# Inverting softmax sums in a 112x8 layout through device memory, with new engine orders

### What does this kernel compute?

```python
Q = (query @ Wq.T + bq).reshape(B, Sq, N_HEADS, D_K).transpose(0, 2, 1, 3)
K = (key_value @ Wk.T + bk).reshape(B, Skv, N_HEADS, D_K).transpose(0, 2, 1, 3)
V = (key_value @ Wv.T + bv).reshape(B, Skv, N_HEADS, D_K).transpose(0, 2, 1, 3)
attn = softmax(einsum('bhqd,bhkd->bhqk', Q, K) / sqrt(D_K))
context = einsum('bhqk,bhkd->bhqd', attn, V).transpose(0, 2, 1, 3).reshape(B, Sq, 512)
x = context @ W_o.T + b_o + query
return (x - mean(x)) / sqrt(var(x) + 1e-5) * gamma + beta
```

### Which lines change?

The four transfers of the E step that spread a unit's sums over 128 partitions (each sum to 32 of them) are replaced. The 896 sums of a unit go to a tile `sums` of 112 partitions by 8 numbers (step E0, beside the two transfers of the products, which stay). VectorE inverts them there in one instruction (N0, in place of N0 and N1, which worked on 128 x 112 each). SyncE waits for that and stores the 896 inverses to a tensor in device memory (E1), waits for the store to land, and reads them back, each to 32 partitions (E2). The multiplication by the inverse (N3) waits for this read; the addition of the high and low products (N2) waits for the two product transfers alone. The tables of steps of all five engines are written anew. The matmuls and the other operations stay as they are.

```diff
@@ -46,30 +30,30 @@
 
 LAG = 3
 PE_STEPS = table(
-    "X0 Y9 X1 M1 V0 S0 X2 X3 Y10 Y11 S1 V1 Y0 S2 Y1 X4 K0 S3 X5 K1 M0 X6 Y2 Y3 S4 X7 T0 Q Y4 T1 Y5 X8 X9 S5 V2 X10 S6 Y6 Y7 Y8 S7 X11",
-    "X0 Y9 V0 M1 X1 V1 S0 Y10 X2 Y11 X3 S1 Y0 X4 K0 S2 Y1 X5 Y2 X6 S3 Q M0 K1 Y3 X7 S4 Y4 X8 V2 S5 X9 Y5 Y6 X10 S6 Y7 X11 Y8 S7",
-    "Y9 X0 V0 Y10 X1 M1 V1 X2 Y11 S0 X3 Y0 X4 Y1 S1 K0 X5 S2 K1 S3 Y2 X6 Q M0 X7 Y3 Y4 S4 V2 X8 S5 Y5 X9 Y6 X10 S6 Y7 Y8 X11 S7",
-    "V0 X0 X1 M1 Y9 V1 X2 S0 Y10 Y11 Y0 S1 X3 K0 X4 X5 S2 Y1 K1 S3 V2 X6 M0 X7 Y2 Y3 Q S4 O0 X8 X9 Y4 Y5 S5 O1 S6 X10 X11 Y6 Y7 S7 Y8")
+    "Y9 M1 X0 V0 X1 S0 Y10 X2 Y11 X3 S1 V1 X4 Y0 S2 K0 X5 Y1 S3 K1 Y2 M0 T0 X6 Y3 X7 S4 Q Y4 X8 S5 Y5 V2 X9 Y6 S6 Y7 T1 X10 X11 Y8 S7",
+    "V0 X0 M1 V1 X1 Y9 S0 X2 Y10 Y11 X3 S1 K0 X4 Y0 S2 X5 Y1 Y2 X6 S3 Q M0 K1 Y3 X7 S4 Y4 X8 Y5 X9 S5 V2 S6 Y6 X10 X11 Y7 S7 Y8",
+    "Y9 X0 V0 X1 M1 V1 X2 S0 Y10 Y11 X3 K0 S1 X4 Y0 X5 Y1 S2 K1 X6 S3 Y2 Y3 X7 Y4 M0 Q S4 X8 V2 S5 Y5 X9 X10 Y6 S6 Y7 X11 Y8 S7",
+    "V0 X0 X1 M1 V1 Y9 S0 Y10 Y11 X2 K0 X3 Y0 S1 K1 S2 X4 V2 S3 Y1 X5 Q M0 Y2 Y3 X6 X7 S4 O0 S5 Y4 X8 X9 Y5 Y6 S6 X10 O1 S7 Y7 X11 Y8")
 ACT_STEPS = table(
-    "X0 M1 X1 V0 D X2 A1 V1 X3 P0 X4 K0 X5 P1 M0 K1 X6 T0 X7 Q X8 X9 P2 T1 X10 V2 A0 X11 P3",
-    "X0 M1 V0 X1 X2 V1 A1 X3 X4 K0 X5 X6 P0 P1 M0 Q K1 X7 X8 V2 P2 X9 P3 A0 X10 X11",
-    "X0 M1 X1 V0 X2 X3 X4 V1 A1 X5 K0 P0 X6 K1 M0 X7 P1 P2 Q X8 P3 X9 A0 X10 V2 X11",
-    "M1 X0 V0 X1 V1 X2 X3 A1 X4 K0 K1 X5 V2 P0 P1 M0 X6 Q X7 X8 P2 A0 X9 P3 X10 X11")
+    "M1 X0 X1 D X2 V0 X3 V1 X4 A1 K0 P0 X5 P1 K1 M0 X6 T0 Q X7 X8 V2 X9 P2 X10 T1 X11 P3 A0",
+    "M1 X0 V0 X1 V1 X2 X3 A1 X4 K0 X5 X6 P0 P1 M0 Q X7 K1 X8 X9 P2 P3 X10 V2 A0 X11",
+    "X0 M1 V0 X1 X2 A1 X3 V1 K0 X4 X5 P0 X6 K1 M0 X7 P1 Q P2 X8 A0 X9 X10 X11 V2 P3",
+    "M1 V0 X0 V1 A1 X1 X2 X3 K0 K1 X4 P0 P1 V2 X5 M0 Q X6 X7 P2 X8 X9 P3 X10 X11 A0")
 DVE_STEPS = table(
-    "S0 G0 S1 V0 S2 V1 G1 P0 K0 S3 F0 K1 P1 F1 S4 Q N0 S5 N1 S6 P2 N2 S7 V2 N3 P3 N4 N5",
-    "S0 V0 S1 V1 S2 K0 S3 P0 Q S4 P1 N0 K1 S5 P2 S6 N1 V2 N2 S7 N3 P3 N4 N5",
-    "S0 V0 S1 V1 S2 K0 S3 P0 K1 S4 P1 Q S5 S6 N0 S7 N1 V2 N2 P2 N3 P3 N4 N5",
-    "V0 S0 V1 S1 S2 K0 S3 K1 V2 P0 N0 N1 S4 Q P1 O0 N2 S5 P2 N3 S6 S7 N4 O1 N5 P3")
+    "S0 S1 G0 V0 V1 S2 G1 F0 K0 P0 S3 K1 N0 S4 F1 N2 Q S5 V2 P1 S6 S7 N3 P2 N4 N5 P3",
+    "S0 V0 S1 V1 S2 K0 S3 N0 N2 P0 Q P1 S4 K1 S5 S6 P2 S7 P3 N3 V2 N4 N5",
+    "V0 S0 V1 S1 S2 N0 K0 S3 P0 N2 K1 S4 Q S5 S6 S7 V2 N3 P1 N4 P2 P3 N5",
+    "V0 S0 V1 S1 K0 S2 N0 N2 K1 S3 P0 V2 P1 S4 Q N3 S5 P2 S6 O0 S7 O1 N4 N5 P3")
 POOL_STEPS = table(
-    "X0 X1 X2 X3 R X4 P0 P1 X5 X6 X7 X8 X9 X10 P2 X11 P3",
-    "X0 X1 X2 X3 P0 X4 X5 X6 P1 P2 X7 X8 X9 P3 X10 X11",
-    "X0 X1 P0 X2 X3 X4 X5 X6 X7 P1 X8 X9 P2 P3 X10 X11",
-    "X0 X1 X2 B0 P0 X3 B1 X4 X5 P1 X6 X7 X8 P2 X9 P3 X10 X11")
+    "P0 X0 X1 R X2 X3 X4 X5 P1 X6 X7 X8 X9 X10 P2 X11 P3",
+    "X0 X1 X2 X3 X4 X5 X6 P0 P1 X7 X8 X9 P2 P3 X10 X11",
+    "X0 X1 X2 X3 X4 X5 X6 P0 X7 P1 P2 X8 X9 X10 X11 P3",
+    "X0 B0 P0 X1 X2 X3 B1 X4 P1 X5 X6 X7 X8 P2 X9 P3 X10 X11")
 SP_STEPS = table(
-    "P0 P1 H1 E P2 T0 W P3 H0 T1",
-    "P0 H1 P1 E P2 P3 H0",
-    "H1 L P0 P1 E P2 P3 H0",
-    "H1 P0 P1 E P2 P3 H0")
+    "P0 H1 P1 E0 P2 E1 T0 E2 P3 H0 W T1",
+    "H1 P0 E0 P1 E1 E2 P2 P3 H0",
+    "H1 E0 P0 P1 P2 E1 P3 E2 L H0",
+    "P0 P1 H1 E0 E1 E2 P2 P3 H0")
 
 
 def wait(engine, semaphore, count):
@@ -96,6 +80,7 @@
     SCALE = float(DK) ** -0.5
     VCOLS = 2 * DK + 1
     PIECE = 512
+    SUMS = GROUP * SQ // QH
     assert D == KT * P and SKV == NKT * KEYS and DK * GROUP == P and PAIR <= 512 and 2 * SPAN >= SKV
 
     N_A = 6
@@ -118,6 +103,7 @@
     PIECE_INDEX = {**{("k", g): g for g in range(4)}, **{("q", g): 4 + g for g in range(4)},
                    **{("v", n): 8 + n for n in range(4)}, **{("o", k): 12 + k for k in range(4)}}
 
+    inverse = nc.dram_tensor("inverse", (GROUP * SQ,), F32, kind="Internal").ap()
     x1 = nc.dram_tensor("x1", (B, SQ, D), F32, kind="Internal").ap()
     x1_t = nc.dram_tensor("x1_t", (B, P, KT, SQ), F32, kind="Internal").ap()
 
@@ -255,6 +241,7 @@
         pv_wide = sb("pv_wide", [P, 3, SQ])
         a_hi = sb("a_hi", [P, UNITS, SQ], F32R)
         a_lo = sb("a_lo", [P, UNITS, SQ], F32R)
+        sums = sb("sums", [P, SUMS])
         y_sb = sb("y_sb", [P, 2, D])
         yt_sb = sb("yt_sb", [P, KT, QH])
         cols = sb("cols", [P, LAYERS, 3, UNITS])
@@ -292,6 +279,10 @@
         pv_done = sem("pv_done")
         pv_taken = sem("pv_taken")
         wide_loaded = sem("wide_loaded")
+        sums_spread = sem("sums_spread")
+        sums_inverted = sem("sums_inverted")
+        sums_stored = sem("sums_stored")
+        sums_wide = sem("sums_wide")
         norm_step = sem("norm_step")
         y_loaded = sem("y_loaded")
         y_biased = sem("y_biased")
@@ -309,8 +300,8 @@
         block = stack.enter_context(nc.Block())
 
         STACK_DMAS = 6
-        WIDE_DMAS = 6
-        NORM_STEPS = 6
+        WIDE_DMAS = 2
+        NORM_STEPS = 4
         NEWTON_STEPS = 5
         f32 = lambda ap: ap.bitcast(F32)
         q_ones = stage[1][0:1, 0:SKV]
@@ -422,6 +413,8 @@
                     free = [value(it.raw(n)[1]) for n in range(it.n_raw())]
                 quotients_done = [value(it.i * (UNITS * NORM_STEPS) + (g - 3) * NORM_STEPS) for g in range(UNITS)]
                 pv_count = [value(it.i * (2 * UNITS) + 2 * (g - 2)) for g in range(UNITS)]
+                inverted = {g: value(it.i * UNITS + (g - 2)) for g in range(UNITS) if it.exists(g, 3)}
+                stored_sums = {g: value(it.i * (16 * UNITS) + 16 * (g - 2)) for g in range(UNITS) if it.exists(g, 3)}
                 twice = value(it.i * 2 - 2)
                 turned = {t: value(it.pj(0, f"T{t}")[1] + 1) for t in range(2) if it.does(0, f"T{t}")}
                 stored = value(it.i * 32 - 32)
@@ -454,7 +447,7 @@
                                 sp.sem_inc(copies_free, 1)
                             sp.wait_ge(proj_taken[staged[g][0]], taken[g])
                             load_stack(g % 2, 0)
-                        elif kind == "E":
+                        elif step == "E0":
 
                             if (it.lo, g) != (0, 3):
                                 sp.wait_ge(norm_step, quotients_done[g])
@@ -463,10 +456,18 @@
                             for part in range(2):
                                 src = pv_sb[part * DK:(part + 1) * DK, :, :].rearrange("d a (b q) -> d (a b) q", b=2)
                                 sp.dma_start(pv_wide[:, part, :], src).then_inc(wide_loaded, 16)
-                            for j in range(GROUP):
-                                one = pv_sb[2 * DK:2 * DK + 1, :, :]
-                                src = bass.AP(one.tensor, one.offset + j * SQ, [[2 * PAIR, 1], [0, DK], [1, SQ]])
-                                sp.dma_start(pv_wide[j:P:GROUP, 2, :], src).then_inc(wide_loaded, 16)
+                            one = pv_sb[2 * DK:2 * DK + 1, :, :]
+                            src = bass.AP(one.tensor, one.offset, [[2 * PAIR, 1], [SUMS, QH], [1, SUMS]])
+                            sp.dma_start(sums[0:QH, :], src).then_inc(sums_spread, 16)
+                        elif step == "E1":
+
+                            sp.wait_ge(sums_inverted, inverted[g])
+                            sp.dma_start(inverse.rearrange("(p n) -> p n", n=SUMS), sums[0:QH, :]).then_inc(sums_stored, 16)
+                        elif step == "E2":
+
+                            sp.wait_ge(sums_stored, stored_sums[g])
+                            src = inverse.rearrange("(j q) -> j q", q=SQ).unsqueeze(0).broadcast_to([DK, GROUP, SQ])
+                            sp.dma_start(pv_wide[:, 2, :], src).then_inc(sums_wide, 16)
                         elif kind == "T":
                             sp.wait_ge(proj_taken[it.pj(g, step)[0]], turned[t])
                             sp.dma_start(x1_t[it.i - 2, :, :, t * QH:(t + 1) * QH], yt_sb[:, :, :]).then_inc(yt_stored, 16)
@@ -714,6 +715,7 @@
 
                 act.wait_ge(pv_done, v * PAIRS + 2 * PER_HEAD * (n + 1))
                 wait(act, wide_loaded, v * (16 * WIDE_DMAS))
+                wait(act, sums_spread, v * 16)
                 nc.scalar.activation(pv_sb[:, n, :], pv[0:VCOLS, n, 0:PAIR], ACT.Copy).then_inc(pv_taken, 1)
 
             def deviation(i):
@@ -803,16 +805,17 @@
                 w = it.i * UNITS + (g - 3)
                 gw = (g - 3) % UNITS
                 bias = cols[:, it.layer if g >= 3 else it.out_layer, 2, gw:gw + 1]
+                if part == 0:
+                    dve.wait_ge(sums_spread, w * 16 + 16)
+                    nc.vector.reciprocal(sums[0:QH, :], sums[0:QH, :]).then_inc(sums_inverted, 1)
+                    return
                 if part > 2:
-                    dve.wait_ge(norm_step, w * NORM_STEPS + part)
-                if part < 2:
-                    if part == 0:
-                        dve.wait_ge(wide_loaded, w * (16 * WIDE_DMAS) + 16 * WIDE_DMAS)
```

(7 more changed lines are left out.)

### What does the profiler show before the change?

The page is one execution under the profiler, slowest core; times in us unless marked ns, Lnnn a source line. Parts: engine busy times, 40 slices in busy tenths (PEclk is TensorE's granted clock), DMA queues, the critical chain, the costliest instruction groups (busy, mean ns, idle before and its releaser), DMA issues.

```text
span 1528.4 us, 35418 instructions
## 1 busy us (share of the span) xinstructions
PE 1457.1 (95%) x10944; PEld 1389.8 (91%) x10944; DVE 1046.1 (68%) x1504; ACT 1078.9 (71%) x2353; POOL 1071.1 (70%) x953
## 2 busy tenths in 40 slices
PE   4999999999999999999999999999999999999983
PEld 4889999999999999999999999989899898999972
DVE  3567776767667686776777677676676766767673
ACT  3677777777777777777777777767777776777671
POOL 4577776768677776776777677676776767767673
PEclk9999999999999999999999999999999999999997
DMA  6668657666766866777676766756767566665742
GB/s 165 107 120 133 139 100 118 141 97 121 129 120 104 128 134 94 139 144 140 136 123 124 149 128 97 130 113 89 141 95 127 108 98 121 113 122 96 109 69 36
DMA packets 127896, 179.41 MB, mean 117 GB/s; under 512 B 30128, under 2 KB 83504, under 8 KB 127792
## 3 DMA queue, kind: packets, MB, share of 16 engines
q1 hardware_dynamic: 127792, 178.18, 65.7%
HBM read 49.30 MB, written 11.01 MB: 39 GB/s over the span
## 4 chain that ended last, share of the span: by engine, by line
PE 86%; DMA 4%; SPq 3%; ACT 2%; DVE 2%; issue 2%; POOL 1%; ACTq 0%; DVEq 0%; POOLq 0%
PE proj L491 15%; PE proj L493 14%; PE proj L492 14%; PE sc L578 10%; PE pv L593 10%; PE pv L594 9%; PE sc L559 6%; PE sc L560 5%; DMA q_stack<-stage_hi 2%; PE sc L567 1%; ACT e_ring L711 1%; SPq L410 1%; SPq L412 1%; DVE row_max L778 1%; ACT e_hi L708 1%
## 5 line engine op out<-in xcount | busy, mean ns | idle before, releaser
L902 POOL TENSOR_TENSOR e_lo<-e_ring,e_hi 125x448 fp32r<-125x448 f32 x768 | 899.8, 1185 | 378.9 <-ACT e_ring L711 310.4
L778 DVE TENSOR_REDUCE row_max<-sc 112x1 f32<-112x752 f32 x512 | 480.0, 937 | 313.1 <-PE sc L560 311.8
L708 ACT ACTIVATE e_hi<-sc 125x448 fp32r<-125x448 f32 x768 | 420.7, 548 | 224.4 <-PE sc L578 128.5
L711 ACT ACTIVATE e_ring<-sc 125x448 f32<-125x448 f32 x768 | 422.7, 550 | 0.0
L593 PE MATMUL pv<-e_hi,v_sb 125*65 125x224 f32 x1536 | 357.9, 270 | 5.4 <-POOL e_lo L902 3.8
L594 PE MATMUL pv<-e_lo,v_sb 125*65 125x224 f32 x1536 | 354.0, 267 | 0.0
L578 PE MATMUL sc<-q_stack,k_stack 128*125 128x224 f32 x1536 | 286.1, 279 | 6.8 <-ACT e_ring L711 6.4
L578 PEld LDWEIGHTS sc<-q_stack,k_stack 128*125 128x125 f32 x1536 | 232.6, 188 | 19.0 <-ACT e_ring L711 14.6
L491 PE MATMUL proj<-w_hi,c_hi 128*125 128x256 f32 x768 | 220.3, 287 | 14.1 <-POOL w_lo L891 14.0
L593 PEld LDWEIGHTS pv<-e_hi,v_sb 125*65 125x65 f32 x1536 | 210.8, 137 | 14.0 <-issue 11.1
L594 PEld LDWEIGHTS pv<-e_lo,v_sb 125*65 125x65 f32 x1536 | 211.1, 137 | 7.8
(11 more groups left out here) (79 smaller groups left out, 2301.4 us busy)
## 6 DMA issues: line engine op xcount, KB each, us to landing
k_stack<-stage_hi SPq DMA_DIRECT2D x256, 187.5 KB, 4.3
k_stack<-stage_lo SPq DMA_DIRECT2D x128, 187.5 KB, 4.9
raw<-in_ctx_t SPq DMA_DIRECT2D x62, 375.0 KB, 3.9
q_stack<-stage_hi SPq DMA_DIRECT2D x256, 56.0 KB, 4.0
pv_wide<-pv_sb SPq DMA_DIRECT2D x128, 112.0 KB, 2.5
raw<-in_w_pieces SPq DMA_DIRECT2D x28, 256.0 KB, 4.1
q_stack<-stage_lo SPq DMA_DIRECT2D x128, 56.0 KB, 4.1
pv_wide<-pv_sb SPq DMA_DIRECT2D x256, 28.0 KB, 3.7
```

What stands on the lines that cost most here:

```text
L708: nc.scalar.activation(e_hi[:, c % 4, :], src, ACT.Exp, scale=SCALE).then_inc(e_hi_act, 1)
L711: nc.scalar.activation(e_ring[0:KEYS, c % 3, :], src, ACT.Exp, scale=SCALE).then_inc(exp_done, 1)
L778: nc.vector.tensor_reduce(row_max[0:QH, j // 2, qt, j % 2:j % 2 + 1], sc[0:QH, 0:2, 0:SPAN], AX.XY, ALU.max).then_inc(max_done, 1)
L902: nc.gpsimd.tensor_tensor(e_lo[:, c % 4, :], e_ring[0:KEYS, c % 3, :], f32(e_hi[:, c % 4, :]), ALU.subtract).then_inc(e_lo_pool, 1)
```

### What were the times without the change?

| | |
|---|---|
| median of 3 runs | 1536.73 us |
| lowest to highest | 1532.05 to 1537.11 us |
| profiled execution, its own time | 1530.24 us |
| its span | 1528.4 us |
| TensorE matmul busy | 1457.1 us (95%) |
| TensorE weight load busy (overlaps the matmuls) | 1389.8 us (91%) |
| VectorE busy | 1046.1 us (68%) |
| ScalarE busy | 1078.9 us (71%) |
| GpSimd busy | 1071.1 us (70%) |
| mean busy share of the 16 DMA engines on the kernel's queue | 65.7% |
| share of TensorE in the chain that ended last | 86% |

### What happened to the run time?

About level: a run takes 0.46% more time than it did.

The changed kernel took 1540.99 us (median of 8 runs, 1538.13 to 1545.37) against 1533.3 us before (median of 8 runs beside them): a ratio of 1.0046, 95% interval 1.0026 to 1.0066. It is slower by about half a per cent. The profiled execution had a span of 1540.6 us, against 1528.4 us before.

A forecast was written before the change was run, and what follows sets the result against it. The prediction took TensorE to bound the kernel where the change acts, busy 1396.55 of 1420 us. It summed -10 us in the middle and +5 us at the end to -5 us: 1532 us, range 1519 to 1545 us.

The forecast's parts named there:

- 10 us to be won in the middle: From 60 to 1480 us: with VectorE freer and new orders, less than half of TensorE's 23.5 us idle time back, about 10 us.
- 5 us at the end: Last 48 us, two units' sums in series: 1.5 to 4.5 us more per unit for store and read-back, some 5 us.
- SyncE's queue: Every unit: the queue stands still for inversion and store, delaying q_stack loads; 0.2 us for each of 64 units, 13 us.
- VectorE freed: 128 reciprocals, 105.5 us, leave VectorE; the new one should nearly vanish; the time counts only where TensorE waits for VectorE.
- The other side: SyncE's queue delay (13 us), the end's 5 us and no gain from the orders: about 1555 us; no separate chance given.

### Why was the prediction wrong?

The forecast was 1532 us, 5 us faster than the 1536.73 us known then: 10 us to be won in the middle, where VectorE is freed, less 5 us at the end. The kernel came out slower, 1541.0 against 1533.3 us.

**The main cause.** ScalarE's instructions for the second layer's loop are fetched anew in every pass, with five transfers in each whole one of either kernel, and the changed kernel loses more by that than the one before. With eight instructions that do nothing added to ScalarE's program ahead of that loop, the changed kernel took 1515.1 us; with 128 of them, which put the loop back where it was against the blocks of instructions, 1542.1 us. The kernel before, moved clear in the same way by 16, took 1520.2 us, against 1535.4 us beside it without. So the refetch cost 27.0 us after the change and 15.2 us before, and the change without it is worth -5.1 us: 27.0 - 15.2 - 5.1 = +6.7 us, which is the 1542.1 less the 1535.4 us of those runs. The runs of the two kernels clear of the refetch, four each, don't overlap (1512.1 to 1516.6 and 1518.3 to 1522.1 us). Most of the cost is TensorE's idle time: from 1000 to 1372 us it was 19.8 us in the changed kernel and 1.6 us with the eight instructions. The rest fits its granted clock: in the changed kernel's profile it was at half behind every jump of that loop, for about 20 us in all, which can cost up to 10 us, and with the eight instructions it was full there.

**The step that failed** is the term of 10 us to be won in the middle. It was drawn from "what the middle can give back is at most the 23.5 us in which TensorE stands idle", and the only way to lose that was named was SyncE's queue. Instead TensorE's idle time from 60 to 1480 us rose from 23.5 to 39.1 us, and four passes of the second layer's loop took 380.9 us in place of 367.6 us. The step counted waits between engines and took it for granted that an engine has its next instruction. It also mixed the stages: the idle time of the middle was spread over 1420 us, while the loop of the first layer had next to none to give (TensorE 299.03 us busy of the 300 us from 200 us on) and the second loop lost its time to the fetch of instructions, and not to a wait that a freer VectorE shortens. The second loop of the kernel before showed it: passes, of one item each, of 90.4 to 93.1 us where 89.1 us were possible, and 19 transfers of instructions in 360 us, where the first loop had none.

**VectorE freed: size right, worth wrong.** Its busy time fell by 68 us over the whole span (1046.1 to 978.4 us), the reciprocals by 93 us. In passes without refetch that bought nothing: 90.1 and 89.9 us in the first loop, 89.1 and 89.2 us in the second, before and after, each kernel moved clear. TensorE is full there (in the second loop busy 371.7 and 370.4 of 372 us). What the change did win lies mainly in items 7 to 9, which are written out between the loops (279.1 to 274.7 us for the three). About 1.7 us of that is again the clock: an estimate from its mean of 0.79 between 852 and 860 us in the kernel before, where the changed one had 1.00 through the three items (each kernel moved clear). That the sum without the refetch comes out at the forecast -5 us is thus no proof of its terms.

**The end: mis-sized, with the wrong sign.** The forecast was 1.5 to 4.5 us more for each of two units, from landings of 2.5 to 4.0 us. The store of 3.5 KB of inverses landed in 1.36 us, the read-back in 2.50 us, and the sums on 112 partitions in 2.09 us where the last of the four wide transfers had needed 4.01 us. From the last copy of the products to the output projection it took 9.0 us instead of 10.8 us, and only one unit stood on the chain: VectorE had finished the last but one by 1512.6 us, before the last copy was out.

**The other side, as it was named, did not happen.** SyncE does stand still for the inversion (175.1 us in 64 waits) and for the store (60.9 us in 56), but behind it the `q_stack` loads held TensorE's weight loads for 10.6 us against 10.0 us before. With the eight instructions these waits stayed (172.7 and 61.8 us), and that kernel was the fastest of all.

**What stays open.** Why the same fetch cost 15 us before and 27 us after is only partly told apart. The number of transfers was the same, five in a pass. Before, the loop began with an operation that waited for TensorE for 1.25 to 1.48 us anyway, and its idle times marked "issue" were at most 0.80 us; TensorE stood idle for 7.9 us from 1000 to 1372 us, and in the profiled execution its clock fell behind two of the four jumps. After, these were 19.8 us and all four. Moving the kernel before by 5 instructions to the changed kernel's place cost it 7 us (1538.8 against 1531.8 us); moving the changed kernel to the place of the one before left it at 1539.6 us, beside the same 1531.8 us. So the place alone gives 7 of the 12 us, and in the changed kernel the order keeps the loss without the place. What in the order does it was not found. How much the orders and the path of the sums each give is open as well: the new orders with the old path took 1739.2 us, since VectorE then stood still 173.2 us for the wide transfers, so they can't be tried apart in this way; the new path with the old orders was not run.

### What carries over to other kernels?

Before forecasting from waits, look for time marked "issue" and for instruction transfers inside loops: a loop that fetches in every pass can lose or win more by a handful of instructions than by the change under study (here 26 us by eight instructions and 5 us by the change), and a comparison of two versions then measures where their loops lie. Pad both versions clear of it and compare again; here that turned +7 us into -5 us. Look at TensorE's granted clock behind a stall as well: here about 20 us at half the clock came on top of 19.8 us of idle time. Read idle time by stage: a mean of 1.7% over the middle was nothing in one loop and instruction supply in the other.

### What did the runs show of the hardware?

Eight semaphore increments on one engine made the whole kernel 26 us faster. The place of ScalarE's loop against the blocks repeats after 128 instructions, by the runs with none (1541.0 us), with 8 (1515.1 us) and with 128 (1542.1 us). With 0.14 MB in 17 transfers a block is about 8 KB here, and between two such transfers of a pass ScalarE ran 122 to 125 instructions in the changed kernel. A body of 309 instructions (the changed kernel's first loop) ran without a transfer from 275 to 635 us, while one of 300 (the second loop before) had 19 transfers from 1010 to 1370 us, five in a whole pass. The stalled operation shifted by five instructions when the loop did (from number 9 to 4 of the body with 5 added before, from 4 to 9 with 123 added to the changed kernel). In the changed kernel a stall after the jump was two idle times of ScalarE, of 1.6 to 2.0 and 3.6 to 3.75 us. Where TensorE stood idle behind it (for 1.13 and 3.59 us at the first), its granted clock fell to 0.50 afterwards, from 1012 to 1016 us for one, and a pass of the kernel before with such a fall (a mean of 0.76 or 0.77 in 7 us) took 92.9 or 93.1 us, one without it (1.00) 91.2 or 90.4 us.
